# Two rows of x on each partition: one load for two tiles in a pairwise bilinear kernel

## Chip, cores and metric

The kernel runs on one core of a Trainium2 chip. The metric is the time of one execution on the device, in microseconds (us); lower is better. A profiled execution gives the rows of the trace.

## What is computed

For each of 4096 samples there are 24 fields of 64 numbers. For every pair of fields i < j (276 pairs) a 64 x 64 matrix of that pair multiplies field i, and the result is multiplied number by number with field j:

```python
FIELD_NUM = 24
i_idx, j_idx = _pair_idx(x.shape[1])      # all pairs i < j
xi = x[:, i_idx, :]                       # x: (4096, 24, 64) float32
xj = x[:, j_idx, :]
return jnp.einsum('bpe,pef->bpf', xi, W) * xj     # W: (276, 64, 64), result (4096, 276, 64)
```

The output has 4096 rows of 70,656 bytes, 289 MB in all; x has rows of 6,144 bytes, 25 MB in all.

## The kernel before

A tile is 128 samples, one per partition; there are 32 tiles. The program is written engine by engine, with semaphores set by hand.

- **ScalarE's queue** loads x, 768 KB per tile, into one of four buffers (`load_x`, L178). Three tiles are loaded ahead; in the loop, tile t first waits until the products of tile t-1 are done (`scaled`) and then issues the load of tile t+3.
- **ScalarE** copies the x of a tile into a rounded form, twice (`x_high`, L182), and **GpSimd** subtracts that from x to get what the rounding lost (`x_low`, L242). Both go to `x_split`, of which there is one. The split of tile t+2 stands at the end of tile t.
- **TensorE** transposes the split, two 128 x 128 blocks per field (L285), in six groups of up to four fields. The groups of tile t+1 are placed between the products of tile t, after fields 9, 11, 13, 15, 19 and 22 (`AHEAD_AFTER`). ScalarE copies each group from PSUM to `xt_sb` (`evacuate`, L195).
- **TensorE** then makes the products of field i with all its partners (L296), 30 pieces per tile, in PSUM slots that rotate by four, and **VectorE** multiplies each piece with the x of the partners into `out_sb` (L365). Before a piece of the output is written again, VectorE waits until its store of the tile before has landed (`stored`).
- **SP's queue** loads W at the start (L161), and then stores each tile in eight pieces of 800 to 1440 KB, each as soon as its products are done (`store`, L169).

The loop runs over four tiles at a time, seven times; the first tile and the last three stand outside it. W is split like x at the start by VectorE, ScalarE and GpSimd (L339, L342, L189, L254). The rows of x and of the output are shared out in this way, so that partition p of tile t holds row 128t + p:

```python
x_tiles = x.rearrange("(t p) f e -> t p (f e)", p=P)
out_tiles = out.rearrange("(t p) q e -> t p (q e)", p=P)
```

Of the kernel before, what the change touches and what calls it, by code (L numbers as in the profile page):

```python
# [4 lines left out]
P = 128  # L5
# [5 lines left out]
def pairwise_bilinear(nc, x, w, out):  # L11
# [10 lines left out]
    B, F, E = x.shape  # L22
    TILES = B // P
    X_BUFFERS = 4
# [12 lines left out]
    for i in range(FIELDS):  # L37
        partners = F - 1 - i
        n = -(-partners // SLOT_PAIRS)
# [49 lines left out]
    W_ON_VECTOR = {0: [0, 1], 1: [3], 4: [5]}  # L89
    W_ON_OTHERS = [n for n in range(len(W_PARTS)) if n not in sum(W_ON_VECTOR.values(), [])]  # L90

    x_tiles = x.rearrange("(t p) f e -> t p (f e)", p=P)
    out_tiles = out.rearrange("(t p) q e -> t p (q e)", p=P)
    w_cols = w.rearrange("e q f -> e (q f)")

    with ExitStack() as ctx:  # L96
        def sb(name, shape, dt=fp32):
            return ctx.enter_context(nc.sbuf_tensor(name, shape, dt))

        def sem(name):  # L100
            return ctx.enter_context(nc.semaphore(name))

        w_split = sb("w_split", [P, PAIRS * E], fp32r)
        x_sb = [sb(f"x_sb{n}", [P, F * E]) for n in range(X_BUFFERS)]
        x_split = sb("x_split", [P, FIELDS, 3, E], fp32r)
        xt_sb = sb("xt_sb", [P, FIELDS, 2, P], fp32r)
        out_sb = sb("out_sb", [P, PAIRS * E])
# [6 lines left out]
        w_high_ready = sem("w_high_ready")  # L114
        w_high_vector = sem("w_high_vector")
        w_ready = [sem(f"w_ready{n}") for n in range(len(W_PARTS))]
        x_loaded = [sem(f"x_loaded{n}") for n in range(X_BUFFERS)]
        x_high_ready = sem("x_high_ready")
        x_split_ready = sem("x_split_ready")
        transposes_ready = sem("transposes_ready")  # L120
# [15 lines left out]
        def number(c, s):  # L136
            return c * X_BUFFERS + s

        def loads(c, s):

            return c + s // X_BUFFERS + 1

        def all_tiles(eng, program):

# [12 lines left out]
        @block.sync  # L157
        def _(sp):
            for n, (i0, i1) in enumerate(W_PARTS):
                cols = pair_cols(i0, i1)  # L160
                sp.dma_start(out_sb[0:E, cols], w_cols[:, cols]).then_inc(w_loaded[n], 16)  # L161

            def store(c, s, first, left):
                tile = number(c, s)
                for n, (i0, i1) in enumerate(CHUNKS):

                    sp.wait_ge(scaled, tile * PRODUCTS + chunk_end[n])
                    cols = pair_cols(i0, i1)
                    sp.dma_start(out_tiles[tile, :, cols], out_sb[:, cols]).then_inc(stored[n], 16)  # L169

            all_tiles(sp, store)
            for n in range(len(CHUNKS)):
                sp.wait_ge(stored[n], 16 * TILES)

        @block.scalar
        def _(act):
            def load_x(c, s):
                act.dma_start(x_sb[s % X_BUFFERS][:], x_tiles[number(c, s)]).then_inc(x_loaded[s % X_BUFFERS], 16)  # L178

            def x_high(c, s, i0, i1):  # L180
                act.wait_ge(x_loaded[s % X_BUFFERS], 16 * loads(c, s))
                nc.scalar.copy(x_split[:, i0:i1, 0:3:2, :],  # L182
                               x_sb[s % X_BUFFERS][:, i0 * E:i1 * E].rearrange("p (i o e) -> p i o e", o=1, e=E)
                               .to_broadcast([P, i1 - i0, 2, E])).then_inc(x_high_ready, 1)

            def w_high(n):
                act.wait_ge(w_loaded[n], 16)
                cols = pair_cols(*W_PARTS[n])
                nc.scalar.copy(w_split[0:E, cols], out_sb[0:E, cols]).then_inc(w_high_ready, 1)  # L189

            def evacuate(tile, g, slot):
                i0, i1 = GROUPS[g]

                act.wait_ge(transposes_ready, tile * len(GROUPS) + g + 1)
                nc.scalar.copy(xt_sb[:, i0:i1].rearrange("p i v b -> p (i v b)"),  # L195
                               slots[slot][:, 0:(i1 - i0) * 2 * P]).then_inc(xt_ready, 1)

            def tile_program(c, s, first, left):
                tile = number(c, s)
                planned = plan(first, left == 0)  # L200
                if first:
                    own = [(n, slot) for kind, n, slot, _ in planned if kind == "own"]
                    load_x(0, 0)
                    x_high(0, 0, *X0_PARTS[0])
                    x_high(0, 0, *X0_PARTS[1])
                    evacuate(0, *own[0])
                    w_high(W_ON_OTHERS[0])
                    load_x(0, 1)
                    for n, slot in own[1:2]:
                        evacuate(0, n, slot)  # L210
                    w_high(W_ON_OTHERS[1])
                    for n, slot in own[2:]:
                        evacuate(0, n, slot)
                    load_x(0, 2)
                    w_high(W_ON_OTHERS[2])

                    x_high(0, 1, 0, FIELDS)
                    for n in W_ON_OTHERS[3:]:
                        w_high(n)
                if left >= 3:  # L220
                    if not first:

                        act.wait_ge(scaled, tile * PRODUCTS)
                    load_x(c, s + 3)
                for kind, n, slot, _ in planned:
                    if kind == "ahead":
                        evacuate(tile + 1, n, slot)
                if left >= 2:

                    x_high(c, s + 2, 0, FIELDS)  # L230

            all_tiles(act, tile_program)

        @block.gpsimd
        def _(pool):
            nc.gpsimd.memset(identity[:], 0.0).then_inc(zeroed, 1)  # L236
            pool.wait_ge(zeroed, 1)
            nc.gpsimd.affine_select(out=identity[:], in_=identity[:], compare_op=ALU.not_equal, fill=1.0, base=0,  # L238
                                    pattern=[[-1, P]], channel_multiplier=1).then_inc(identity_ready, 1)

            def x_low(s, i0, i1):
                nc.gpsimd.tensor_tensor(x_split[:, i0:i1, 1, :],  # L242
                                        x_sb[s % X_BUFFERS][:, i0 * E:i1 * E].rearrange("p (i e) -> p i e", e=E),
                                        x_split[:, i0:i1, 0, :], ALU.subtract).then_inc(x_split_ready, 1)

            for n, fields in enumerate(X0_PARTS):
                pool.wait_ge(x_high_ready, n + 1)
                x_low(0, *fields)

            def w_low(k):  # L250
                n = W_ON_OTHERS[k]
                pool.wait_ge(w_high_ready, k + 1)
                cols = pair_cols(*W_PARTS[n])
                nc.gpsimd.tensor_tensor(w_split[E:2 * E, cols], out_sb[0:E, cols], w_split[0:E, cols],  # L254
                                        ALU.subtract).then_inc(w_ready[n], 1)

            pool.wait_ge(x_split_ready, len(X0_PARTS))
            for k in range(3):  # L260
                w_low(k)
            pool.wait_ge(w_ready[W_ON_OTHERS[2]], 1)
            pool.wait_ge(x_high_ready, splits(1))
            x_low(1, 0, FIELDS)
            pool.wait_ge(x_split_ready, splits(1))
            for k in range(3, len(W_ON_OTHERS)):
                w_low(k)
            pool.wait_ge(w_ready[W_ON_OTHERS[-1]], 1)

            def tile_program(c, s, first, left):  # L270
                if left >= 2:

                    pool.wait_ge(x_high_ready, splits(number(c, s + 2)))
                    x_low(s + 2, 0, FIELDS)

            all_tiles(pool, tile_program)
# [58 lines left out]
        def _(dve):  # L335
# [8 lines left out]

            def tile_program(c, s, first, left):
                tile = number(c, s)
                x_tile = x_sb[s % X_BUFFERS]
                for kind, n, slot, _ in plan(first, left == 0):
                    if kind != "product":
                        continue  # L350
                    i, j0, jn = products[n]
                    if first and j0 == 0:
                        for part in W_ON_VECTOR.get(i, []):
                            split_w(part)
                    if n in chunk_start and not first:

                        dve.wait_ge(stored[chunk_start.index(n)], 16 * tile)
                    if n == 0:

                        dve.wait_ge(x_loaded[s % X_BUFFERS], 16 * loads(c, s))  # L360

                    dve.wait_ge(product_ready, tile * PRODUCTS + n + 1)
                    o = (FIRST_PAIR[i] + j0) * E
                    xj = (i + 1 + j0) * E
                    nc.vector.tensor_tensor(out_sb[:, o:o + jn * E], slots[slot][:, 0:jn * E],  # L365
                                            x_tile[:, xj:xj + jn * E], ALU.mult).then_inc(scaled, 1)
# [20 lines left out]
```

## Time and profile before

| | before |
|---|---|
| device time, median of 3 runs | 811.64 us (810.85 to 811.93) |
| span of the profiled execution, first to last instruction | 810.4 us |
| TensorE matmul busy | 763.9 us (94% of the span) |
| VectorE busy | 684.6 us (84%) |
| ScalarE busy | 280.5 us (35%) |
| GpSimd busy | 135.3 us (17%) |
| DMA | 319.32 MB, mean 394 GB/s |

The page gives the profiled execution's time as its span; the timed runs include what lies around the first and last instruction, and their median is 1.2 us above that span. Busy shares are averages over the whole run. Rows of the trace are in us from the start of the span unless marked ns; PE is TensorE's matmuls, DVE is VectorE, ACT is ScalarE, POOL is GpSimd, SP is SyncE, and ACTq and SPq are the instruction queues of ScalarE and SP, where DMAs are issued.

### The profile page before, as it was taken

To read this page: it belongs to the slowest core of one execution; us is meant where nothing else is said; L and a number is where in the kernel's file an instruction comes from. 1 tells how busy PE (TensorE), PEld (TensorE's weight loads), DVE (VectorE), ACT (ScalarE), POOL (GpSimd) and SP (SyncE) were. 2 spreads that over 40 slices of the span, in tenths; PEclk is the share of its full clock that TensorE was granted. 3 is DMA by queue.
4 is the path that set the end of the run, shared out by engine and by line. 5 is a ranking of instruction groups with operands and counts; after the bars stand their busy time and mean duration, and the time that the engine had idled before them with its cause. 6 is when DMAs were issued, how large, how long until landed. Compare 5 with 4: busy or idle time off the path is not lost.

```text
span 810.4 us, 14250 instructions
## 1 busy us (share of the span) xinstructions
PE 763.9 (94%) x4736; PEld 666.7 (82%) x4736; DVE 684.6 (84%) x968; ACT 280.5 (35%) x231; POOL 135.3 (17%) x44
## 2 busy tenths in 40 slices
PE   4779999999999999999999999999999999999995
PEld 3668888888888888888888888888888888888883
DVE  6859888889888888988888988888988888898886
ACT  3543333432333442333443333343233344233320
POOL 5561111101111101111100111110111110111100
PEclk9999999999999999999999999999999999999998
DMA  9979999999999999999999999999999999998888
GB/s 210 295 294 406 409 405 408 409 415 413 408 407 408 405 404 421 408 408 406 407 402 420 413 403 411 403 409 411 415 407 406 409 403 406 420 409 372 365 367 366
DMA packets 42207, 319.32 MB, mean 394 GB/s; under 512 B 4752, under 2 KB 4752, under 8 KB 21456
## 3 DMA queue, kind: packets, MB, share of 16 engines
q1 hardware_dynamic: 37584, 293.95, 89.8%
q10 hardware_dynamic: 4608, 25.17, 8.2%
q8 instruction: 10, 0.16, 0.1%
q14 instruction: 5, 0.04, 0.0%
HBM read 29.69 MB, written 289.41 MB: 394 GB/s over the span
## 4 chain that ended last, share of the span: by engine, by line
PE 84%; ACT 8%; DVE 3%; POOL 2%; issue 1%; DMA 1%; ACTq 0%; DVEq 0%
PE slot L296 63%; PE slot L285 21%; ACT xt_sb L195 8%; POOL w_split L254 2%; DVE out_sb L365 1%; DVE w_split L339 1%; DMA out_sb<-w_dram 1%; DVE w_split L342 1%; POOL x_split L242 0%; ACT w_split L189 0%; ACTq L178 0%; DVEq L96 0%
## 5 line engine op out<-in xcount | busy, mean ns | idle before, releaser
L365 DVE TENSOR_TENSOR out_sb<-slot,x_sb 128x640 f32<-128x640 f32 (+9 forms) x960 | 666.1, 763 | 110.1 <-PE slot L296 108.2
L296 PE MATMUL slot<-w_split,xt_sb 128*128 128x512 f32 (+7 forms) x3264 | 635.4, 346 | 11.6 <-DVE out_sb L365 3.2
L296 PEld LDWEIGHTS slot<-w_split,xt_sb 128*128 128x128 f32 x3264 | 507.2, 191 | 90.3 <-DVE out_sb L365 15.8
L195 ACT CAST xt_sb<-slot 128x1024 fp32r<-128x1024 f32 x192 | 187.8, 979 | 494.7 <-PE slot L285 494.7
L285 PE MATMUL slot<-identity,x_split 128*128 128x128 f32 x1472 | 198.9, 278 | 26.6 <-ACT xt_sb L195 15.8
L242 POOL TENSOR_TENSOR x_split<-x_sb,x_split 128x1472 fp32r<-128x1472 f32 (+2 forms) x33 | 109.3, 3313 | 616.2 <-ACT x_split L182 616.2
L285 PEld LDWEIGHTS slot<-identity,x_split 128*128 128x128 f32 x1472 | 166.9, 142 | 45.0 <-ACT xt_sb L195 19.3
L182 ACT CAST x_split<-x_sb 128x2944 fp32r<-128x2944 f32 (+2 forms) x33 | 85.3, 2586 | 3.5 <-DMA x_sb<-x_dram 3.5
L254 POOL TENSOR_TENSOR w_split<-out_sb,w_split 64x2624 fp32r<-64x2624 f32 (+4 forms) x5 | 25.2, 5056 | 11.7 <-ACT w_split L189 11.6
L339 DVE CAST w_split<-out_sb 64x1472 fp32r<-64x1472 f32 (+3 forms) x4 | 10.6, 2643 | 7.8 <-DMA out_sb<-w_dram 7.8
L189 ACT CAST w_split<-out_sb 64x2624 fp32r<-64x2624 f32 (+4 forms) x5 | 9.7, 1956 | 2.3 <-DMA out_sb<-w_dram 2.3
L342 DVE TENSOR_TENSOR w_split<-out_sb,w_split 64x1472 fp32r<-64x1472 f32 (+3 forms) x4 | 8.0, 2002 | 0.1
L182 ACT ACT_TABLE_LOAD x1 | 1.3, 1283 | 1.2 <-PEq L380 1.2
L238 POOL TENSOR_SCALAR_AFFINE_SELECT identity<-identity 128x128 f32<-128x128 f32 x1 | 0.3, 292 | 0.2 <-POOL identity L236 0.2
L236 POOL MEMSET identity<- 128x128 f32 x1 | 0.2, 204 | 0.3 <-POOLq L380 0.3
L380 POOL MEMSET const-float32-0.0<- 128x1 f32 x1 | 0.1, 99 | 0.2 <-issue 0.2
L380 POOL MEMSET const-bfloat16-1.0<- 128x1 bf16 x1 | 0.1, 102 | 0.0
L380 POOL MEMSET const-uint8-127<- 128x1 uint8 x1 | 0.1, 102 | 0.0
L380 POOL MEMSET const-float32-1.0<- 128x1 f32 x1 | 0.1, 99 | 0.0
## 6 DMA issues: line engine op xcount, KB each, us to landing
out_dram<-out_sb SPq DMA_DIRECT2D x32, 1440.0 KB, 5.4
out_dram<-out_sb SPq DMA_DIRECT2D x32, 1312.0 KB, 5.6
out_dram<-out_sb SPq DMA_DIRECT2D x32, 1184.0 KB, 5.8
out_dram<-out_sb SPq DMA_DIRECT2D x32, 1152.0 KB, 5.0
out_dram<-out_sb SPq DMA_DIRECT2D x32, 1056.0 KB, 6.1
out_dram<-out_sb SPq DMA_DIRECT2D x32, 960.0 KB, 6.1
out_dram<-out_sb SPq DMA_DIRECT2D x32, 928.0 KB, 6.4
out_dram<-out_sb SPq DMA_DIRECT2D x32, 800.0 KB, 6.7
```

The lines of the kernel that those rows point to most:

```text
L182: nc.scalar.copy(x_split[:, i0:i1, 0:3:2, :], x_sb[s % X_BUFFERS][:, i0 * E:i1 * E].rearrange("p (i o e) -> p i o e", o=1, e=E) .to_broadc ...
L189: nc.scalar.copy(w_split[0:E, cols], out_sb[0:E, cols]).then_inc(w_high_ready, 1)
L195: nc.scalar.copy(xt_sb[:, i0:i1].rearrange("p i v b -> p (i v b)"), slots[slot][:, 0:(i1 - i0) * 2 * P]).then_inc(xt_ready, 1)
L238: nc.gpsimd.affine_select(out=identity[:], in_=identity[:], compare_op=ALU.not_equal, fill=1.0, base=0, pattern=[[-1, P]], channel_multipl ...
L242: nc.gpsimd.tensor_tensor(x_split[:, i0:i1, 1, :], x_sb[s % X_BUFFERS][:, i0 * E:i1 * E].rearrange("p (i e) -> p i e", e=E), x_split[:, i0 ...
L254: nc.gpsimd.tensor_tensor(w_split[E:2 * E, cols], out_sb[0:E, cols], w_split[0:E, cols], ALU.subtract).then_inc(w_ready[n], 1)
L285: done = nc.tensor.transpose(slots[slot][:, at:at + P], x_split[:, i, v:v + 2, :].rearrange("p v e -> p (v e)").bitcast(fp32), identity[:])
L296: done = nc.tensor.matmul(slots[slot][:, a * E:b * E], xt_sb[:, i, v, :], w_split[:, (q + a) * E:(q + b) * E], start=(v == 0), stop=(v == 1))
L339: nc.vector.tensor_copy(w_split[0:E, cols], out_sb[0:E, cols]).then_inc(w_high_vector, 1)
L342: nc.vector.tensor_tensor(w_split[E:2 * E, cols], out_sb[0:E, cols], w_split[0:E, cols], ALU.subtract).then_inc(w_ready[n], 1)
L365: nc.vector.tensor_tensor(out_sb[:, o:o + jn * E], slots[slot][:, 0:jn * E], x_tile[:, xj:xj + jn * E], ALU.mult).then_inc(scaled, 1)
L380: nc = bacc.Bacc("TRN2", target_bir_lowering=False, num_devices=1)
```

## The change

Tiles come in pairs. Of each 256 rows, partition p holds rows 2p and 2p+1, and tile 2k takes the even rows and tile 2k+1 the odd rows of the pair. So the x of two tiles is one run of 12,288 bytes per partition, and one load of 1536 KB brings it into one of two buffers (of the same total size as the four before). The stores keep their pieces and sizes, but neighbouring partitions of a store now write rows that are 141,312 bytes apart. In the loop, only even tiles load: tile t waits for the products of tile t-1 and loads the pair t+2, t+3. The first pair is loaded in two halves, the first of them with a semaphore of its own. The split of t+2 still stands at the end of tile t, and TensorE's, VectorE's and GpSimd's work is the same.

```diff
-    x_tiles = x.rearrange("(t p) f e -> t p (f e)", p=P)
-    out_tiles = out.rearrange("(t p) q e -> t p (q e)", p=P)
+    x_pairs = x.rearrange("(t p r) f e -> t p (r f e)", p=P, r=2)
+    out_tiles = out.rearrange("(t p r) q e -> t r p (q e)", p=P, r=2)
...
-        x_sb = [sb(f"x_sb{n}", [P, F * E]) for n in range(X_BUFFERS)]
+        x_sb = [sb(f"x_sb{n}", [P, 2, F * E]) for n in range(X_BUFFERS // 2)]
...
-        x_loaded = [sem(f"x_loaded{n}") for n in range(X_BUFFERS)]
+        x_first = sem("x_first")
+        x_loaded = [sem(f"x_loaded{n}") for n in range(X_BUFFERS // 2)]
...
+        def x_of(s):
+            return x_sb[s // 2 % 2][:, s % 2]
+
+        def wait_x(eng, c, s):
+            if s == 0:
+                eng.wait_ge(x_first, 16)
+            else:
+                eng.wait_ge(x_loaded[s // 2 % 2], 16 * loads(c, s))
...
-                    sp.dma_start(out_tiles[tile, :, cols], out_sb[:, cols]).then_inc(stored[n], 16)
+                    sp.dma_start(out_tiles[2 * c + s // 2, s % 2, :, cols], out_sb[:, cols]).then_inc(stored[n], 16)
...
             def load_x(c, s):
-                act.dma_start(x_sb[s % X_BUFFERS][:], x_tiles[number(c, s)]).then_inc(x_loaded[s % X_BUFFERS], 16)
+                act.dma_start(x_sb[s // 2 % 2][:].rearrange("p r e -> p (r e)"),
+                              x_pairs[2 * c + s // 2]).then_inc(x_loaded[s // 2 % 2], 16)
+
+            def load_half(r, loaded):
+                act.dma_start(x_sb[0][:, r], x_pairs[0, :, r * F * E:(r + 1) * F * E]).then_inc(loaded, 16)
...
-                    load_x(0, 0)
+                    load_half(0, x_first)
...
-                    load_x(0, 1)
+                    load_half(1, x_loaded[0])
...
-                if left >= 3:
-                    if not first:
-
-                        act.wait_ge(scaled, tile * PRODUCTS)
-                    load_x(c, s + 3)
+                if not first and s % 2 == 0 and left >= 2:
+
+                    act.wait_ge(scaled, tile * PRODUCTS)
+                    load_x(c, s + 2)
```

Elsewhere `x_sb[s % X_BUFFERS]` becomes `x_of(s)`, and the waits for x become `wait_x`.

**ScalarE in the loop, around the start of a tile.** Here is the end of one tile and the start of the next as ScalarE's program had it. The copy to `xt_sb` is the last group's, the copy to `x_split` is the split of two tiles on, and the wait for `scaled` and the load belong to the next tile.

```order
L195 CAST xt_sb<-slot 128x768 [waits transposes_ready]
L181 ISA
L182 CAST x_split<-x_sb 128x23x2x64 [waits x_loaded3]
L223 REGISTER_ALU
L178 ISA [waits scaled]
L178 DMA x_sb<-x_dram 128x1536
L194 ISA
L195 CAST xt_sb<-slot 128x1024 [waits transposes_ready]
```

Now the same place reads as follows where an even tile begins, and, below that, where an odd tile begins.

```order
L210 CAST xt_sb<-slot 128x768 [waits transposes_ready]
L152 ISA
L197 CAST x_split<-x_sb 128x23x2x64 [waits x_loaded1]
L237 REGISTER_ALU
L189 ISA [waits scaled]
L189 DMA x_sb<-x_dram 128x3072
L209 ISA
L210 CAST xt_sb<-slot 128x1024 [waits transposes_ready]
```

```order
L210 CAST xt_sb<-slot 128x768 [waits transposes_ready]
L152 ISA
L197 CAST x_split<-x_sb 128x23x2x64 [waits x_loaded0]
L209 ISA
L210 CAST xt_sb<-slot 128x1024 [waits transposes_ready]
```

The load has doubled in size at the even tile; at the odd tile the wait for `scaled` and the load are gone. The split that ends the even tile waits for the load that was issued at that tile's start.

**ScalarE in the first tile, from its last group of copies on.** Before:

```order
L195 CAST xt_sb<-slot 128x768 [waits transposes_ready]
L178 DMA x_sb<-x_dram 128x1536
L189 CAST w_split<-out_sb 64x1600 [waits w_loaded6]
L182 CAST x_split<-x_sb 128x23x2x64 [waits x_loaded1]
L189 CAST w_split<-out_sb 64x1920 [waits w_loaded7]
L189 CAST w_split<-out_sb 64x2304 [waits w_loaded8]
L178 DMA x_sb<-x_dram 128x1536
L195 CAST xt_sb<-slot 128x1024 [waits transposes_ready] x5
```

Now:

```order
L210 CAST xt_sb<-slot 128x768 [waits transposes_ready]
L189 DMA x_sb<-x_dram 128x3072
L204 CAST w_split<-out_sb 64x1600 [waits w_loaded6]
L197 CAST x_split<-x_sb 128x23x2x64 [waits x_loaded0]
L204 CAST w_split<-out_sb 64x1920 [waits w_loaded7]
L204 CAST w_split<-out_sb 64x2304 [waits w_loaded8]
L210 CAST xt_sb<-slot 128x1024 [waits transposes_ready] x5
```

One load of two tiles stands where the first of two loads stood, and the second is gone.

## Rows read from the trace of the kernel before

**Rows 1.** The page's chain that ended last: shares of the span by engine.
```profile
PE 84%; ACT 8%; DVE 3%; POOL 2%; issue 1%; DMA 1%; ACTq 0%; DVEq 0%
```
**Rows 2.** The chain in order of time, one tile: start us, us, what.
```profile
415.91 1.03 ACT xt_sb L195
...
418.40 1.02 ACT xt_sb L195
```
**Rows 3.** Stretches of 24 us: length, busy us (instructions), granted clock, DMA share, GB/s.
```profile
396.00:420.00 24.00, 23.42 (x150) 20.55 (x149) 20.81 (x30) 8.43 (x7) 3.37 (x1) 1.00 1.01 410
...
748.00:772.00 24.00, 23.42 (x149) 20.43 (x148) 20.65 (x31) 8.44 (x7) 3.36 (x1) 1.00 0.91 374
```
**Rows 4.** Instructions on x_sb: count, duration ns min/median/max, first and last start.
```profile
L178 ACTq DMA_DIRECT2D x_sb<-x_dram x32: 334/344/1152, 0.7 to 709.2; - x32
L178 ACTq MOVE x_sb<-x_dram x28: 29/29/29, 59.8 to 709.2; - x28
...
DMA to landing us min/median/max: 5.2/5.7/14.7
```
**Rows 5.** Who waited for whom: us in total, times, longest us.
```profile
DVE out_sb L365 <- PE slot L296: 108.2, 131, 3.1
DVE w_split L339 <- DMA out_sb<-w_dram: 7.8, 1, 7.8
...
SPq L169 <- DVE out_sb L365: 654.1, 256, 19.4
...
ACT xt_sb L195 <- PE slot L285: 494.7, 190, 9.7
ACT x_split L182 <- DMA x_sb<-x_dram: 3.5, 1, 3.5
```
**Rows 6.** Timeline, last tiles: start us, us, engine, line, what, [idle before].
```profile
732.13 0.87 PE L285 MATMUL slot<-identity,x_split 128*128 128x128 f32 x6 [0.51 <-ACT xt_sb L195]
...
756.28 0.87 PE L285 MATMUL slot<-identity,x_split 128*128 128x128 f32 x6 [0.51 <-ACT xt_sb L195]
```
**Rows 7.** DMA queues (q1 SP's, q10 ScalarE's): packets, MB, share of 16 engines.
```profile
q1 hardware_dynamic: 37584, 293.95, 89.8%
q10 hardware_dynamic: 4608, 25.17, 8.2%
```
**Rows 8.** Timeline around the start of a tile in the loop.
```profile
414.50 1.36 DVE L365 TENSOR_TENSOR out_sb<-slot,x_sb 128x576 f32<-128x576 f32 x2 [0.51 <-PE slot L296]
...
418.60 0.69 DVE L365 TENSOR_TENSOR out_sb<-slot,x_sb 128x192 f32<-128x192 f32 x3 [0.47 <-PE slot L296]
...
420.60 0.34 ACTq L178 DMA_DIRECT2D x_sb<-x_dram  x1
...
421.07 2.66 ACT L182 CAST x_split<-x_sb 128x2944 fp32r<-128x2944 f32 x1
423.81 3.37 POOL L242 TENSOR_TENSOR x_split<-x_sb,x_split 128x1472 fp32r<-128x1472 f32 x1 [20.68 <-ACT x_split L182]
...
432.23 1.03 PE L285 MATMUL slot<-identity,x_split 128*128 128x128 f32 x8
```
**Rows 9.** DMA issues from 60 to 160 us: loads, KB each, median us to landing.
```profile
x_sb<-x_dram ACTq DMA_DIRECT2D x5, 768.0 KB, 6.3
```
**Rows 10.** Instructions on out_dram: the stores of the whole run.
```profile
L169 SPq DMA_DIRECT2D out_dram<-out_sb x256: 332/332/355, 26.7 to 802.6; - x128
...
DMA to landing us min/median/max: 3.7/6.0/7.9
```
**Rows 11.** Timeline at the start: the third and fourth load, and a split.
```profile
34.28 0.33 ACTq L178 DMA_DIRECT2D x_sb<-x_dram  x1
...
34.75 1.15 ACTq L178 DMA_DIRECT2D x_sb<-x_dram  x1
...
60.28 2.66 ACT L182 CAST x_split<-x_sb 128x2944 fp32r<-128x2944 f32 x1
```

More of the change, by code:

```diff
@@ L177, in load_x @@
             def load_x(c, s):
-                act.dma_start(x_sb[s % X_BUFFERS][:], x_tiles[number(c, s)]).then_inc(x_loaded[s % X_BUFFERS], 16)
+                act.dma_start(x_sb[s // 2 % 2][:].rearrange("p r e -> p (r e)"),
+                              x_pairs[2 * c + s // 2]).then_inc(x_loaded[s // 2 % 2], 16)
+            def load_half(r, loaded):
+                act.dma_start(x_sb[0][:, r], x_pairs[0, :, r * F * E:(r + 1) * F * E]).then_inc(loaded, 16)
             def x_high(c, s, i0, i1):
-                act.wait_ge(x_loaded[s % X_BUFFERS], 16 * loads(c, s))
+                wait_x(act, c, s)
                 nc.scalar.copy(x_split[:, i0:i1, 0:3:2, :],
-                               x_sb[s % X_BUFFERS][:, i0 * E:i1 * E].rearrange("p (i o e) -> p i o e", o=1, e=E)
+                               x_of(s)[:, i0 * E:i1 * E].rearrange("p (i o e) -> p i o e", o=1, e=E)
                                .to_broadcast([P, i1 - i0, 2, E])).then_inc(x_high_ready, 1)
@@ L242, in x_low @@
                 nc.gpsimd.tensor_tensor(x_split[:, i0:i1, 1, :],
-                                        x_sb[s % X_BUFFERS][:, i0 * E:i1 * E].rearrange("p (i e) -> p i e", e=E),
+                                        x_of(s)[:, i0 * E:i1 * E].rearrange("p (i e) -> p i e", e=E),
                                         x_split[:, i0:i1, 0, :], ALU.subtract).then_inc(x_split_ready, 1)
@@ L346, in tile_program @@
                 tile = number(c, s)
-                x_tile = x_sb[s % X_BUFFERS]
+                x_tile = x_of(s)
                 for kind, n, slot, _ in plan(first, left == 0):
@@ L358, in tile_program @@
                     if n == 0:
-                        dve.wait_ge(x_loaded[s % X_BUFFERS], 16 * loads(c, s))
+                        wait_x(dve, c, s)
                     dve.wait_ge(product_ready, tile * PRODUCTS + n + 1)
```

## The prediction, made before the run

> **What bounds the kernel now.** I read the chain of waits first, then one tile of it, then who waits for whom, and only then the DMA, because the two could easily be confused here. Of the chain that ended last, 84% is TensorE and 1% DMA [rows 1]. Inside one tile the only pieces that are not TensorE are two PSUM copies on ScalarE of 1.0 us each [rows 2]. In a stretch of 24 us TensorE is busy for 23.42 us [rows 3], with the granted clock at 1.00, which is the 2.4 GHz level.
>
> The length of a tile comes from the loads: 28 of the 32 loads of x are issued in the loop, one per tile, the first at 59.8 us and the last at 709.2 us [rows 4]. 649.4 us over 27 intervals is 24.05 us per tile.
>
> The DMA engines look just as full: the DMA share is 1.01 in a tile with a load [rows 3]. Two readings say that they are not the pace. First, VectorE, which must find an output piece stored before it writes it again, is listed waiting for TensorE and, once, for a piece of W, never for a store; SP waits 654.1 us for VectorE, so stores wait for products and not the reverse [rows 5]. Second, the last three tiles have no load of x beside them. The DMA share falls to 0.91 [rows 3], and the tile does not get shorter: from one group of six transposes to the next it is 756.28 - 732.13 = 24.15 us [rows 6]. Nine per cent of the DMA given back bought nothing.
>
> **How full the DMA is.** This matters, since a full resource that is hidden today can turn up tomorrow. Stores take 0.91 x 24.15 = 22.0 us of all 16 engines per tile. A load of 768 KB takes 8.2% of 810.4 us over 32 = 2.08 us [rows 7]. Together 24.06 us, by a count in which a packet that waits behind another queue's is counted for its waiting too. The other estimate: 374 GB/s at a share of 0.91 make 411 GB/s when busy, against 410 GB/s in a tile with a load [rows 3]. So the margin per tile is between nothing and some 0.1 us; I take 0.1 us, since a true excess would add up over 28 tiles and no store is ever waited for.
>
> **The change, part by part.**
>
> *Loads: 28 in the loop become 14 of 1536 KB, and the four ahead of it become three.* The bytes are the same. Two loads cost the DMA 2 x 2.08 = 4.16 us; one of double size costs no more than that at the same rate, and at the rate of the stores (411 GB/s) 1.573 MB / 411 GB/s = 3.83 us. The saving is 0 to 0.33 us per pair, at most 14 x 0.33 = 4.7 us of DMA time. TensorE's work covers all of it: term 0, with 4.7 us kept as the end below.
>
> *The load comes later.* Before, tile t issues the load of t+3, and the split of t+2 (ScalarE, L182) stands at the end of tile t: a lead of two tiles. Now an even tile t loads t+2 and t+3 at its start and the split of t+2 still stands at its end: a lead of one tile. The load is issued at 420.60, and the split one tile later starts at 421.07 + 24.05 = 445.1 [rows 8], so 24.5 us are there. Behind the split come GpSimd's subtraction, which ends at 427.18, and the first transposes that need it, at 432.23: another 5.0 us before TensorE would wait. Landing in the early loop is 6.3 us (median), and the longest of all loads 14.7 us [rows 4, 9]. Twice these, for twice the bytes, are 12.6 and 29.4 us, against 24.5 + 5.0 = 29.5 us. Even the far end is covered: 0. Without the cover it costs 14 us for each us of lateness, one wait per pair.
>
> *Queued behind that wait.* ScalarE still waits at an even tile for the products of the tile before, as it did at every tile. What stands behind it are the copies of the transposes, the first 12 us later (transposes at 432.23, load at 420.60 [rows 8]). ScalarE's waits are all for transposes, 494.7 us, and for a load of x once, at the start, 3.5 us [rows 5]. Dropping the wait, and one DMA issue of 0.34 us [rows 4], from each odd tile is worth 0.
>
> *Bursts.* A tile with a load now asks the DMA for 22.0 + 4.16 = 26.2 us, 2.1 us over the period; the next asks for 22.0 and gives 2.05 us back. Stores land up to 2.1 us later in turn. The longest landing now is 7.9 us [rows 10]; 10.0 us then. The last piece of the output is written within 414.50 to 419.29 (4.8 us) [rows 8], so it has at least 24.05 - 4.8 - 10.0 = 9.2 us left before VectorE wants it again: 0.
>
> *Start and end.* The first two loads keep their size and place. The next two were issued at 34.28 and 34.75 and become one at 34.28, needed by the split at 60.28 [rows 11]: 26 us for the same bytes. The last load stays at the tile that begins at 709.2 us; the last store is issued at 802.6 [rows 10], four tiles on, when the burst is drained. 0.
>
> *The stores' rows.* A partition's row of the output is 70,656 bytes; neighbours were that far apart and are now 141,312. No row shows stores at another pitch. The nearest is the loads, whose rows are 6,144 bytes apart: 0.786 MB in 2.08 us is 378 GB/s, 8% under the stores' 411. So one bound is 8% slower (1.8 us per tile), the other 8% faster. I take 0: eleven times closer rows did not run faster, so pitch as such shows no price. The Trainium skill (DMA: Bandwidth & Descriptors, Latency and other measured facts) says that row pitches at large powers of two cost copy rate, 207 against 214 GB/s at 512 KiB and half at 4 MiB, and that a few KiB of padding cure it. 138 KiB is no such pitch, and no run here shows one; if it acted like 512 KiB, 3.3% of 22.0 us would be 0.7 us per tile and by that the sum would be about 830 us, an estimate from that page.
>
> **Sum.** All terms are 0 on the path. The profiled execution spans 810.4 us; the median of the runs shown is 811.64, 1.2 us above it, and I forecast **811.6 us**. I call 0.2%, or 1.6 us, no change: a measurement of this kernel tells no less.
>
> **Rivals.**
>
> *Stores slow down (slower).* With some 0.1 us of margin per tile, the stores decide as soon as they take 0.5% longer: the excess piles up in SP's queue and the last store lands late by all of it. At 3% it is 0.66 - 0.1 = 0.56 us x 31 tiles = 17 us, so 829 us; the bounds are 813 and, at 8%, 811.6 + 31 x 1.7 = 864. For it: the full DMA. Against it: the even rate at a far smaller pitch.
>
> *The load is late, or the burst disturbs the start (slower).* At 1 us beyond the cover, 14 us: 826 us. Against it: a median landing of 6.3 us must grow more than fourfold.
>
> *The DMA was the pace after all (faster).* Then the 4.7 us count, and it is 807 us. The Trainium skill (DMA: Bandwidth & Descriptors, Rules for kernel authors) asks for at least 1 MiB per DMA, and the loads pass it only now; the trace agrees that a load has the lower rate (378 to 411 GB/s). Against it: tiles without loads are no shorter [rows 6].
>
> **How the numbers follow.** Forecast 0.82 (the time within 0.2%: 810.0 to 813.3). Stores slower 0.08 and late load 0.04: slower 0.12. DMA as the pace 0.06: faster 0.06. The range keeps the first case and the near ends of the others: 809.9 to 813.8.
>
> **What would show it.** Right: the period, now read over 13 intervals of two tiles, stays 48.1 us; VectorE still waits for no store, ScalarE for no load in the loop; landing of a load under 13 us; store landings swing by some 2 us from tile to tile. Wrong: store landings that grow through the run, or a wait at the split (L197 after the change), or a tile shorter than 24.0 us, which would mean that the DMA set the pace.

## The result, and the profile after

The changed kernel takes 821.34 us (median of 4 runs, 820.37 to 821.68) against 811.36 us for the kernel before: the ratio is 1.0119, interval 1.0104 to 1.0133. The forecast was no change, 811.6 us in a range of 809.9 to 813.8. It is 10 us slower. The profiled execution spans 819.5 us and took 821.29; the one of before spanned 810.4.

The chain that ended last, by engine and then by line, shows the DMA where there was next to none in [rows 1]:

```profile
PE 72%; DMA 12%; ACT 7%; DVE 4%; POOL 2%; issue 2%; DVEq 0%; SPq 0%
PE slot L310 55%; PE slot L299 17%; DMA out_dram<-out_sb 11%; ACT xt_sb L210 7%; DVE out_sb L379 2%; POOL w_split L268 2%; DVE w_split L353 1%; DMA out_sb<-w_dram 1%; DVE w_split L356 1%; POOL x_split L256 0%; ACT w_split L204 0%; SPq L180 0%; DVEq L376 0%; DVEq L97 0%
```

Who waited for whom (us in total, times, longest us), beside [rows 5]: VectorE now waits 12 times for a store to land, which it never did. The load of x is not late: ScalarE waits for x once, at the start, as before.

```profile
DVE out_sb L379 <- PE slot L310: 104.2, 125, 3.4
...
DVE out_sb L379 <- DMA out_dram<-out_sb: 6.9, 12, 1.2
...
ACT x_split L197 <- DMA x_sb<-x_dram: 3.4, 1, 3.4
```

DMA issues from 60 to 160 us, then from 460 to 560 us (count, KB each, median us to landing): the same store, the first of a tile, lands later and later through the run.

```profile
out_dram<-out_sb SPq DMA_DIRECT2D x5, 1440.0 KB, 7.6
```
```profile
out_dram<-out_sb SPq DMA_DIRECT2D x4, 1440.0 KB, 16.5
```

Before, in the same two stretches:

```profile
out_dram<-out_sb SPq DMA_DIRECT2D x5, 1440.0 KB, 5.9
```
```profile
out_dram<-out_sb SPq DMA_DIRECT2D x4, 1440.0 KB, 5.2
```

In the changed kernel that is 8.9 us over 400 us, or 16.6 tiles: **0.53 us per tile**. It costs at two places. The waits for stores make VectorE's last product later: the last store is issued at 806.2 us instead of 802.6 [rows 10], 3.6 us. And that store lands late: 819.5 - 806.2 = 13.3 us to the end of the span, against 810.4 - 802.6 = 7.8 us, 5.5 us. Together 9.1 us, the whole difference of the spans. The instructions on `out_dram`, after:

```profile
L180 SPq DMA_DIRECT2D out_dram<-out_sb x256: 332/332/360, 26.6 to 806.2; - x128
...
DMA to landing us min/median/max: 3.7/14.7/23.1
```

Now the puzzle. A queue that grows should mean that the DMA moves less per us than is asked of it. In stretches of 96 us (length, busy us, granted clock, DMA share, GB/s) the kernel before moved this:

```profile
252.00:348.00 96.00, 93.68 (x593) 82.17 (x591) 83.22 (x120) 33.73 (x28) 13.46 (x4) 1.00 1.00 408
...
444.00:540.00 96.00, 93.67 (x593) 82.15 (x592) 83.22 (x120) 33.74 (x28) 13.45 (x4) 1.00 1.00 408
```

and the changed one this, while its landings grew to three times those of before:

```profile
252.00:348.00 96.00, 93.68 (x593) 82.17 (x592) 83.22 (x120) 33.51 (x29) 13.49 (x4) 1.00 1.00 408
...
444.00:540.00 96.00, 93.68 (x592) 82.18 (x592) 83.22 (x120) 33.55 (x28) 13.48 (x4) 1.00 1.01 408
```

The same 408 GB/s, and TensorE's 93.68 us are the same too. The answer is in the semaphore of a store. It rises in 16 steps, and the trace has the time of each. For the store of 1440 KB of tile 21 of the changed kernel they are, in us:

```
548.91 548.92 548.95 548.98 548.99 549.00 549.02 549.03
549.04 549.05 549.07 549.10 549.11 549.21 549.69        560.29
```

Fifteen steps come within 0.8 us of each other, and **one comes 10.6 us behind**. The store counts as landed when the last has come.

That a step is one DMA engine's share can be read at the end of the run. From 813.6 us on, the trace has a single row of DMA packets, one behind the other: eight of 7,680 bytes (eight of the 128 rows of the 960 KB store, a sixteenth), one of 4 bytes, eight of 9,216 bytes (a sixteenth of the 1152 KB store, the last of all), and one of 4 bytes, just before the last step of the run. The DMA share (of 16 engines) and the GB/s from 814 to 819 us are those of one engine (a sixteenth of 408 GB/s is 25.5):

```profile
814.00:819.00 5.00, 0.00 (x0) 0.00 (x0) 0.00 (x0) 0.00 (x0) 0.00 (x0) 0.50 0.06 24
```

This engine is not slow when it works alone: its packets take 291 and 347 ns, and the median packet of these sizes took 291 and 355 ns in the kernel before. It is behind. The mean over 16 engines hardly moves, and neither the DMA share nor the GB/s of a long stretch can show it. The lag of the last step, counted from the median of the 16, grows from tile to tile; that of the second last is 1.6 us or less at the four tiles below. Lags of the last step in us, at the 1440 KB store of four tiles, for all runs whose stores were whole:

```
                 tile 5  tile 13  tile 21  tile 27
before              1.2      0.6      0.4      0.4
after               2.8      6.8     11.3     12.0
e1_rows             1.0      0.4      0.4      0.3
e2_burst            2.3      6.0      9.4     11.8
e3_halves           2.6      4.8      6.5      7.9
e4_late_half        2.8      8.9     12.4     12.0
e5_every_other      1.5      0.7      0.6      0.2
e6_spaced           1.4      0.8      0.7      0.4
e7_later            1.4      1.8      1.3      1.0
e8_sp               2.8      4.9      4.8      4.8
e9_short_split      2.6      7.2     12.0     11.9
e11_two_thirds      1.1      2.9      3.3      4.1
e12_store_waits     1.8      1.1      0.9      0.9
e13_with_store      1.7      2.0      1.5      1.3
```

### The profile page after: what moved, and what is told of

It is laid out like the page before. It is cut to its first block, busy times and chain, and to the rows that moved or that the text cites. A ratio compares the mean times of both kernels' runs of the same rounds, so it can differ in the third digit from the quotient of the medians.

```text
span 819.5 us, 14193 instructions
## 1 busy us (share of the span) xinstructions
PE 764.6 (93%) x4736; PEld 665.4 (81%) x4736; DVE 685.2 (84%) x968; ACT 280.5 (34%) x231; POOL 135.3 (17%) x44
## 4 chain that ended last, share of the span: by engine, by line
PE 72%; DMA 12%; ACT 7%; DVE 4%; POOL 2%; issue 2%; DVEq 0%; SPq 0%
PE slot L310 55%; PE slot L299 17%; DMA out_dram<-out_sb 11%; ACT xt_sb L210 7%; DVE out_sb L379 2%; POOL w_split L268 2%; DVE w_split L353 1%; DMA out_sb<-w_dram 1%; DVE w_split L356 1%; POOL x_split L256 0%; ACT w_split L204 0%; SPq L180 0%; DVEq L376 0%; DVEq L97 0%
## 5 line engine op out<-in xcount | busy, mean ns | idle before, releaser
L268 POOL TENSOR_TENSOR w_split<-out_sb,w_split 64x2624 fp32r<-64x2624 f32 (+4 forms) x5 | 25.2, 5053 | 11.2 <-ACT w_split L204 11.1
L353 DVE CAST w_split<-out_sb 64x1472 fp32r<-64x1472 f32 (+3 forms) x4 | 10.6, 2638 | 7.7 <-DMA out_sb<-w_dram 7.7
```

What stands on the lines that cost most here:

```text
L353: nc.vector.tensor_copy(w_split[0:E, cols], out_sb[0:E, cols]).then_inc(w_high_vector, 1)
```

## The experiments

The kernel before stood at 811.5 to 812.1 us beside them; each ratio is to it, with its interval. Three theories stood at first: the stores' pitch (P), the load's long rows (L) and the burst of twice the bytes (B).

**The rows alone (e1_rows).** The kernel before, with

```diff
-    x_tiles = x.rearrange("(t p) f e -> t p (f e)", p=P)
-    out_tiles = out.rearrange("(t p) q e -> t p (q e)", p=P)
+    x_tiles = x.rearrange("(t p r) f e -> t r p (f e)", p=P, r=2)
+    out_tiles = out.rearrange("(t p r) q e -> t r p (q e)", p=P, r=2)
```

> The kernel before with nothing but the new rows: partition p holds rows 2p and 2p+1, so the stores' rows are 141,312 bytes apart and the loads' 12,288, but one load of 768 KB per tile, four buffers, three tiles ahead. Theory P (the pitch of the stores costs): about 821 us, and store landings that grow to 15 us and more. Theories B and L below: 811 us, store landings near 6 us.

Measured: 811.59 us, ratio 1.0000 (0.9988 to 1.0011). From 460 to 560 us:

```profile
out_dram<-out_sb SPq DMA_DIRECT2D x4, 1440.0 KB, 5.2
```

P falls: stores 141,312 bytes apart cost nothing. The Trainium skill (DMA: Bandwidth & Descriptors, Latency and other measured facts) gives a loss for row pitches at large powers of two. This pitch is none, and the run agrees, at a ratio of 1.0000.

**The burst alone (e2_burst).** The changed kernel, with

```diff
-    x_pairs = x.rearrange("(t p r) f e -> t p (r f e)", p=P, r=2)
-    out_tiles = out.rearrange("(t p r) q e -> t r p (q e)", p=P, r=2)
+    x_pairs = x.rearrange("(t r p) f e -> t p r (f e)", p=P, r=2)
+    out_tiles = out.rearrange("(t r p) q e -> t r p (q e)", p=P, r=2)
```

> The changed kernel with the rows of before: one load of 1536 KB for two tiles, but each partition gets two rows of 6,144 bytes from two blocks of 128 rows, and the stores' rows are 70,656 bytes apart. Theory B (the burst of twice the bytes is what costs, whatever its rows): about 821 us, store landings that grow to 15 us and more. Theory L (the load's long rows of 12,288 bytes cost, by longer or slower packets) and theory P: about 811 us, store landings of 6 to 9 us.

Measured: 817.21 us, ratio 1.0077 (1.0049 to 1.0105); store landings grow to 14.8 us. Most of the loss, without a long row or a changed pitch. B holds, but some 4 us are missing.

**Two halves right behind each other (e3_halves).**

```diff
-                act.dma_start(x_sb[s // 2 % 2][:].rearrange("p r e -> p (r e)"),
-                              x_pairs[2 * c + s // 2]).then_inc(x_loaded[s // 2 % 2], 16)
+                for r in range(2):
+                    act.dma_start(x_sb[s // 2 % 2][:, r],
+                                  x_pairs[2 * c + s // 2, :, r * F * E:(r + 1) * F * E]).then_inc(x_loaded[s // 2 % 2], 16)
```

> The changed kernel with the load of a pair issued as two DMAs right behind each other, the even rows and then the odd rows, in rows of 6,144 bytes that lie 12,288 apart. The stores are the changed kernel's. Theory B: about 821 us, as the burst is the same. Theory L: about 811 us. Theory P: 821 us.

Measured: 815.71 us, ratio 1.0048 (1.0031 to 1.0065). The same bytes at once, in two DMAs and short rows, cost less than half of the loss. Neither B nor L alone gives this number.

**By partitions, 12 us apart (e4_late_half).**

```diff
-                    load_x(c, s + 2)
+                    load_x(c, s + 2, 0, P // 2)
...
                         evacuate(tile + 1, n, slot)
+                        if n == 0 and not first and s % 2 == 0 and left >= 2:
+                            load_x(c, s + 2, P // 2, P)
```

> The changed kernel with the load of a pair cut by partitions: 64 partitions at the start of the even tile, the other 64 some 12 us later, behind the first copy of transposes. Rows stay 12,288 bytes long and the stores as changed. Theory B: about 811 us, as the burst is halved. Theory L: about 821 us, as every packet is as long as in the changed kernel. Theory P: 821 us.

Measured: 829.11 us, ratio 1.0209 (1.0192 to 1.0227), the slowest of all. As a test of B and L it failed, since it brought in something else, and kept the lag as well (12.4 us at tile 21): a load into 64 neighbouring partitions is slower for the same bytes. At the load of 420 us, half of the 16 steps had come after 7.3 us, against 5.3 us in the next run, where every other partition is loaded. Its queue's share, in which waiting counts too, was 10.5%, against 9.3% for the changed kernel's:

```profile
q10 hardware_dynamic: 2688, 25.17, 10.5%
```
```profile
q10 hardware_dynamic: 2448, 25.17, 9.3%
```

**Every other partition, 12 us apart (e5_every_other).** The same cut, but with `x_sb[...][k:P:2]` and `x_pairs[..., k:P:2]` for k = 0 and then 1.

> The changed kernel with the load of a pair cut into its even partitions at the start of the even tile and its odd partitions some 12 us later: rows of 12,288 bytes, bursts of 768 KB that reach all the partitions' range. Theory B (the burst costs): 811 to 812 us, store landings of 6 to 9 us. Theory L (the long rows cost too, apart from the burst): about 815 us, since the two together cost 10 us and the burst with short rows 5.

Measured: 812.59 us, ratio 1.0018 (1.0005 to 1.0030). Rows of 12,288 bytes in bursts of half the size: the loss is all but gone. L falls as a cause by itself.

**Even rows, odd rows 12 us later (e6_spaced).** The same, with `x_sb[...][:, r]` and the half rows of `x_pairs`.

> The changed kernel with the load of a pair cut into even rows at the start of the even tile and odd rows some 12 us later, in rows of 6,144 bytes. Theories B and L: 811 to 812 us, as neither the burst nor the long rows are left; the lead of one tile instead of two stays. If the shorter lead or fewer buffers cost, 815 us or more.

Measured: 812.50 us, ratio 1.0011 (1.0001 to 1.0021). The shorter lead costs at most 0.2%, which the prediction called no change.

**The whole load, 12 us later (e7_later).**

```diff
-                if not first and s % 2 == 0 and left >= 2:
-
-                    act.wait_ge(scaled, tile * PRODUCTS)
-                    load_x(c, s + 2)
...
                         evacuate(tile + 1, n, slot)
+                        if n == 0 and not first and s % 2 == 0 and left >= 2:
+                            act.wait_ge(scaled, tile * PRODUCTS)
+                            load_x(c, s + 2)
```

> The changed kernel with its load of 1536 KB moved some 12 us later into the even tile, behind the first copy of transposes. Theory B: about 821 us, wherever the burst stands. Theory C (the load collides with what happens at the start of a tile: the split on ScalarE and GpSimd and the first stores): 811 to 814 us. If it only lands too late for the split, ScalarE waits for x in the loop.

Measured: 811.09 us, ratio 0.9998 (0.9986 to 1.0010). Here B falls: the full burst, in long rows, costs nothing at another place of the tile. ScalarE did wait for x in the loop, 5.1 us in eight waits (the row has the 3.3 us at the start too), and TensorE had cover for it:

```profile
ACT x_split L197 <- DMA x_sb<-x_dram: 8.5, 9, 3.3
```

**The load on SP's queue (e8_sp).** The load leaves ScalarE's program, and SP's `store` begins with

```diff
+                if not first and s % 2 == 0 and left >= 2:
+                    nxt = s + 2
+                    sp.dma_start(x_sb[nxt // 2 % 2][:].rearrange("p r e -> p (r e)"),
+                                 x_pairs[2 * c + nxt // 2]).then_inc(x_loaded[nxt // 2 % 2], 16)
```

> The changed kernel with the load of 1536 KB issued on SP's queue, ahead of the even tile's stores, instead of ScalarE's: it then stands in line with the stores and runs beside no other queue. Theory B, if the bytes at once are what costs: about 821 us. Theory Q (two queues on the same engines cost, and the long load makes them meet for longer): 811 to 814 us.

Measured: 811.04 us, ratio 0.9995 (0.9985 to 1.0004). The same load, 0.6 us earlier in the tile and in line with the stores: no loss. One step still lags, but by no more than 5 us at the 1440 KB stores, and it stops there; landings from 460 to 560 us:

```profile
out_dram<-out_sb SPq DMA_DIRECT2D x4, 1440.0 KB, 10.6
```

The Trainium skill (DMA: Bandwidth & Descriptors, Issuing engines are not separate DMA queues) says that DMAs issued from several engines run on the same 16 DMA engines and interleave, so that a second issuer only saves the time of issuing. By that the queue should not matter. Here it made 821 us of 811, and the measurement decides.

**Without most of the split (e9_short_split).**

```diff
-                    x_high(c, s + 2, 0, FIELDS)
+                    x_high(c, s + 2, 0, 1)
...
-                    x_low(s + 2, 0, FIELDS)
+                    x_low(s + 2, 0, 1)
```

> The changed kernel with the split in the loop cut to the first of 23 fields, on ScalarE and on GpSimd: the other fields of x are not split again, so this part of the computation is left out. The load stays at the start of the even tile, now beside nothing of the split. Theory C (load and split collide on the buffers): 811 to 813 us. Theory S (one of the 16 DMA engines is starved while all of them read for over 2 us, falls behind at every load and holds up the landing of every store): about 821 us, with store landings that grow to 15 us and more.

Measured: 821.57 us, ratio 1.0119 (1.0102 to 1.0136), just the changed kernel's. The split at the start of the tile has no part in it, and that half of theory C falls; its other half, the first stores, is left.

**Almost without stores (e10_small_stores).** Each store writes two pairs: `cols = slice(FIRST_PAIR[i0] * E, (FIRST_PAIR[i0] + 2) * E)`.

> The changed kernel with every store cut to two of its pairs (64 KB instead of 800 to 1440 KB): most of the output is not written. The loads of 1536 KB then run almost alone. Theory S: a load still lands late, 8 us and more, because one engine is starved by the reads of the other 15, while the time falls to about 810 us since no store is late. If the stores are needed for a load to be slow: the load lands in about 6 us (1.573 MB at 411 GB/s, and some 2 us around it).

One run: 805.69 us. The loads, over the whole run:

```profile
x_sb<-x_dram ACTq DMA_DIRECT2D x15, 1536.0 KB, 6.4
```

Reading alone starves no engine: the load lands in 6.4 us instead of 11. Theory S, as stated, falls in this half; the stores are needed. The run also bears out what bounds the kernel: with 16.8 MB stored (256 times 64 KB) instead of 289 it is only 6 us faster.

**Two thirds, and a third later (e11_two_thirds).** The cut of e6_spaced, at 8,192 of the 12,288 bytes of a row.

> The changed kernel with two thirds of the pair's load (1024 KB, rows of 8,192 bytes) at the start of the even tile and the last third some 12 us later. Theory S: between 768 KB (812 us) and 1536 KB (821 us), 813 to 817 us, with store landings that grow more slowly.

Measured: 812.73 us, ratio 1.0018 (1.0003 to 1.0033), just under the forecast of 813 to 817. The lag does grow, to 4.1 us, but slowly, as it would if the size of the burst there set how much the engine loses at each load.

At this point the store that follows the load was suspect. At the start of a tile there is a gap in the stores: SP issues the last store of one tile at 418.84 us and the first of the next at 423.95, and ScalarE issues the load between them (changed kernel, timeline):

```profile
419.98 0.34 ACTq L189 DMA_DIRECT2D x_sb<-x_dram  x1
```
```profile
423.95 0.33 SPq L180 DMA_DIRECT2D out_dram<-out_sb  x1
```

So the load stands in a gap of the stores: its first packet moves at 422.84 us, and that store's first only at 427.54, when the load is all but done. In the first 3.5 us of such a load's packets (all loads from 180 to 520 us) 3 to 4% of the bytes moved are the stores'. In e9_short_split it is the same, in e2_burst and e3_halves 4 to 5%, in e11_two_thirds (at its 1024 KB) 23 to 27%, in e4_late_half (at the first 64 partitions) 18 to 26%; in the kernel before and in e1_rows, e5_every_other, e6_spaced and e7_later, which lose next to nothing, it is 35 to 65% at every load. The lag grows where a load moves almost alone.

**The first store waits for the load (e12_store_waits).** In SP's `store`, ahead of the first piece:

```diff
+                    if n == 0 and not first and s % 2 == 0 and left >= 2:
+                        sp.wait_ge(x_loaded[(s + 2) // 2 % 2], 16 * loads(c, s + 2))
```

> The changed kernel in which the first store of an even tile waits until that tile's load of 1536 KB has landed, so that store and load no longer meet. Theory M (one DMA engine is held up where the first store of the tile joins a load that has been reading alone for some 1.2 us): 811 to 813 us, a load that lands in 6 to 8 us, store landings that do not grow. If reading 1536 KB in one go beside any store still under way is enough: about 821 us.

Measured: 811.79 us, ratio 1.0006 (0.9989 to 1.0024). SP waits 175.4 us in 14 waits for the loads. The first store of such a tile is issued 13.4 us behind the last of the tile before (tile 16), 8.3 us later than the 5.1 us of the changed kernel, and yet the loss is gone:

```profile
SPq L180 <- DMA x_sb<-x_dram: 175.4, 14, 13.2
```

The load landed in 11.9 us (from 460 to 560 us), not in the 6 to 8 expected: the last stores of the tile before run beside it (35 to 41% of the bytes of its first 3.5 us are theirs, and those of 1152 KB land in 13.8 us). So the wait took away the meeting with the first store, and with it the time that the load has alone.

**The load enters with the first store (e13_with_store).**

```diff
-                    act.wait_ge(scaled, tile * PRODUCTS)
+                    act.wait_ge(scaled, tile * PRODUCTS + chunk_end[0])
```

> The changed kernel with its load moved some 4 us later, behind the products of the first stored piece, so that it enters the queues together with the tile's first store. Theory M: 811 to 813 us, as no load has the engines to itself before a store joins, and the two alternate from the start, as in the run with the load 12 us later. If any meeting of this load with a store near the start of the tile is enough: 815 to 821 us.

Measured: 811.64 us, ratio 0.9997 (0.9985 to 1.0009). The load and the tile's first store are issued within 0.01 us of each other (423.73 and 423.74 us), their packets alternate (44 to 47% of the bytes of the load's first 3.5 us are the stores'), and four us of delay are enough. From 460 to 560 us:

```profile
out_dram<-out_sb SPq DMA_DIRECT2D x4, 1440.0 KB, 8.7
```

No version is faster than the kernel before: the three lowest ratios, 0.9995 to 0.9998, have intervals that contain 1. TensorE sets the pace in all of them.

## Why the prediction was wrong

*What bounds the kernel, and the period:* right up to tile 22. TensorE is busy for 93.68 us of 96 before and after, and almost without stores the time falls only to 805.69 us. Over all 13 intervals a pair of tiles takes (711.6 - 83.3) / 13 = 48.3 us instead of 48.1, because VectorE waits for stores in tiles 22, 24, 26 and 28:

```profile
L189 ACTq MOVE x_sb<-x_dram x14: 29/29/29, 83.3 to 711.6; - x14
```

*Loads:* right at 0 on the path. That one load of double size costs the DMA no more than two is not shown: its queue's share, in which waiting counts, went from 8.2% [rows 7] to 9.3%. A slip without effect is that 14 x 0.33 is 4.6 us and not 4.7.

*Load later, the wait on ScalarE, start:* right. ScalarE waits for no load of x in the loop, and a load lands in 11.2 us (median), within the forecast 13.

*The stores' rows:* right at 0 (e1_rows). Of the rivals, "stores slow down" had the sign and even the mechanism of the price, an excess that piles up in SP's queue until the last store is late; its cause, the pitch, is excluded. Its sum, with the measured 0.53 us per tile as the excess, would be 0.53 x 31 = 16 us. Only 9.1 us came: from tile 22 on VectorE's waits make the stores later, which holds the lag near 12 us, and the last three tiles, which have no load, let the engine make good a part of it.

*Bursts:* **this step failed.** It said that a tile with a load asks 2.1 us too much of the DMA, that the next gives it back, and that stores would land up to 2.1 us later in turn. It took the 16 DMA engines for one pool with one share. The pool did give it back: 408 GB/s before and after, and the middle of the 16 steps of the 1440 KB store comes 7.5 us after the issue at tile 20 and 4.8 us at tile 21. One engine did not. At each load of 1536 KB that moves almost alone on another queue than the stores, that engine loses some 1.1 us (0.53 us per tile, two tiles per load) that it has no time to make good, since the margin was put at 0.1 us per tile for the mean of all 16. The term was 0; it measured 9.1 us of the profiled span.

*End:* wrong with it. The last store was to be issued "when the burst is drained". The lag at the 1440 KB store is 12.1 us at tile 28 and 7.3 us at tile 31, and at the last store of all it is 7.1 us against 1.7 us before: the 5.5 us by which that store lands later.

*What would show it wrong:* store landings that grow through the run were named, and are what came.

Shown is that one engine falls behind (the steps, and the packets at the end), that it goes with a large load that moves almost alone ahead of the tile's first store (e7_later, e12_store_waits and e13_with_store each put stores beside it, in their own way, and lose nothing) and on another queue than the stores (e8_sp changes that and still moves almost alone, at 8 to 11%), and that pitch, split and a load without stores are not the cause. That it is the same engine from store to store is inferred: when the last step of tile 21's first store comes, at 560.29 us, the other 15 are done with three further stores (by 552.8, 555.7 and 558.2 us), whose last steps also come some 11 us or more later; an engine that takes the stores in order, as at the end of the run, cannot have been on time for those. Left open is why one engine and which, and why short rows (e2_burst, e3_halves) lose less; no run took one engine out of a load.

## What to carry to other kernels

A DMA is done when its slowest engine is done, so at a DMA share near 1.00 an edit that is even "on average" can still cost: look at how landings move through the run, and at the spread of a semaphore's steps, not at the share or at GB/s. When landings grow while the GB/s stay, one engine may be behind, as here. Before making a transfer bigger, look at what runs beside it and behind it; here four us of delay, or the stores' own queue, made the same transfer free.

## What was not expected of the hardware

The queue that a load is issued on decided 10 us: 821.34 us on ScalarE's, 811.04 us on SP's, in line with the stores. There one engine also fell behind, but by no more than 5 us at the 1440 KB stores. A possible reason is that an engine which is late in line also reads late, when the others are done. The steps of the loads from 200 us on agree: the last came 12.4 to 12.7 us after the issue, on ScalarE's queue 10.5 to 11.5 us, while the second last came at 8.6 to 9.2 us on both. No run tests whether that is why the lag stops.

A load into 64 neighbouring partitions was dear: with two such loads the kernel took 829.11 us, while the same bytes into every other partition, at the same two places, took 812.59 us.
